# An attention block's projection on one core: the rotary sine products on VectorE, the normalisation on ScalarE

## The chip, the cores and the metric

The kernel runs on one core of one Trainium2 chip. The metric is the device time of one execution in microseconds (us), the median of the runs shown. The engines are TensorE (PE in the profile), VectorE (DVE), ScalarE (ACT), GpSimd (POOL) and SyncE (SP), which here only issues transfers.

## The reference

The input is a sequence of 4096 rows of 256 numbers in float32. A small vector gives six modulation vectors (two shifts, two scales, two gates). What is computed, cut to what matters here:

```
h = layernorm(x) * (1 + ca) + sa
q, k, v = h @ Wq.T, h @ Wk.T, h @ Wv.T         # 16 heads of 16
q = q * cos + rotate_every_two(q) * sin         # k the same way
x = x + ga * (causal_softmax(q k.T / 4) v) @ Wo.T
h = layernorm(x) * (1 + cb) + sb
x = x + gb * experts(h)                         # second norm, a mix, eight experts in turn
```

The change lies in the first two and a half of these lines: the first layer norm and the rotation of queries and keys.

## The kernel before, in words

There are four stages, each a block with one instruction list for each engine, and semaphores between the engines: the projection (`project_block`), the attention (`attend_block`, by far the longest), the mix (`mix_block`) and the experts. At the end of a block all engines meet. The change touches the projection alone.

The projection works through 8 chunks of 512 rows. Each chunk passes these steps:

- SP loads x (`load_x`, L396) and the table of cosine and sine (`load_cs`, L405), each in two buffers.
- VectorE forms mean and variance (`moments`, L494 and L498), four tiles of 128 rows each.
- GpSimd forms 1/sqrt(variance + eps) (`inverse_std`, L458 and L461), on 128x4 numbers.
- VectorE normalises to xn (`normalise`, L506), which has one buffer only.
- TensorE turns xn (L680); ScalarE adds shift and scale on the way out to hT (`modulate`, L619).
- TensorE multiplies by the weights of q and k (L693) and of v (L704). ScalarE takes qk out (`take_qk`, L629; one buffer) and v (`take_v`, L635). The even and the odd places of the heads are two halves, eo = 0 and 1, of 128x1024 each.
- VectorE multiplies qk by the cosine into rot (`by_cos`, L516), GpSimd by the sine into rest (`by_sin`, L471), and VectorE adds or subtracts them crosswise (`rotate`, L526).
- The result goes to memory in two parts that add up to it: ScalarE rounds it to p1 (`part1`, L646), VectorE takes the remainder as p2 (`cut`, L536), and SP stores each part in four transfers (`store`, L415) to parts_scratch, from which the attention loads.

Every engine has its own `slot` function, called for c = 0 to 8 (`slots`; 1 to 4 by a loop of two slots that runs twice), and works through its list strictly in order. "Slot c" means this call, "cos(c)" and the like the step for chunk c. In slot c before, VectorE does rotate(c-1), normalise(c+1), cos(c), moments(c+2), cut(c-1); ScalarE does p1(c-1), qk(c), hT(c+1), v(c); TensorE qk(c), turn(c+1), v(c); GpSimd sin(c), then inverse_std(c+2); SP the table for c+1, the stores of p1(c-1), x(c+3), the stores of p2(c-1). p1(c) waits until the stores of p1(c-1) have landed (`stored[0]`), cut(c) until those of p2(c-1) have (`stored[1]`). When slot 8 is done, VectorE prepares the modulation of later stages (`modulation`), and the block ends when the last store has landed.

Of the kernel before, what the change touches and what calls it, by code (L numbers as in the profile page):

```python
# [22 lines left out]
ACT = mybir.ActivationFunctionType  # L23
AX_X = mybir.AxisListType.X

P = 128
# [6 lines left out]
CW = 512  # L33
CHUNKS = S // CW
TILES = CW // P
HALF = D // P
# [275 lines left out]
def alone(engine, passed):  # L312

    engine.sem_inc(passed, 1)
# [11 lines left out]
def project_block(nc, sem, bank, ctx, a, v_all):  # L326
# [3 lines left out]
    def sb(name, shape, dt=F32):  # L330
        return ctx.enter_context(nc.sbuf_tensor(name, shape, dt))
# [14 lines left out]
    xs = sb("xs", [P, 2, TILES, D])  # L346
    stats = sb("stats", [P, 2, TILES, 6])
    mv = sb("mv", [P, 2, TILES, 2])
    var_e = sb("var_e", [P, 2, TILES])
    rstd = sb("rstd", [P, 2, TILES])  # L350
    xn = sb("xn", [P, TILES, D])
    hT = sb("hT", [P, 2, HALF, CW])
    cs = sb("cs", [P, 2, 2, CW])
# [12 lines left out]
    cs_in = [sem("cs_in0"), sem("cs_in1")]  # L366
    st_done, mv_done, var_done, rstd_done, xn_done = (sem("st_done"), sem("mv_done"), sem("var_done"),
                                                      sem("rstd_done"), sem("xn_done"))
    hT_ps, hT_ev = sem("hT_ps"), sem("hT_ev")
    qk_ps, qk_ev = sem("qk_ps"), sem("qk_ev")  # L370
    v_ps, v_ev = sem("v_ps"), sem("v_ev")
# [15 lines left out]
    with nc.Block() as block:  # L387
# [59 lines left out]
        @block.gpsimd  # L447
        def _(pool):
            nc.gpsimd.memset(half_neg[:, :], -0.5).then_inc(const_p, 1)
            nc.gpsimd.memset(ones[:, :], 1.0).then_inc(ones_set, 1)  # L450
            pool.wait_ge(const_p, 1)

            def inverse_std(i, off):
                pool.wait_ge(mv_done, TILES * (i * 2 + off + 1))
                if off >= 2:
                    pool.wait_ge(xn_done, TILES * (i * 2 + off - 1))
                alone(pool, passed_pool)
                nc.gpsimd.tensor_scalar(var_e[:, off % 2, :], mv[:, off % 2, :, 1], EPS, None, ALU.add)\  # L458
                    .then_inc(var_done, 1)
                pool.wait_ge(var_done, i * 2 + off + 1)  # L460
                nc.gpsimd.tensor_tensor(rstd[:, off % 2, :], var_e[:, off % 2, :], half_neg[:, :], ALU.pow)\  # L461
                    .then_inc(rstd_done, 1)

            def by_sin(i, off):
                par = off % 2
                pool.wait_ge(cs_in[par], 16 * (i + off // 2 + 1))
                if off:
                    pool.wait_ge(rot_done, 2 * (i * 2 + off - 1))
                for eo in range(2):
                    pool.wait_ge(qk_ev, 2 * (i * 2 + off) + eo + 1)  # L470
                    nc.gpsimd.tensor_tensor(rest[:, par, eo, :, :], qk[:, eo, :, :],  # L471
                                            cs[:, par, 1:2, :].broadcast_to([P, 2, CW]), ALU.mult)\
                        .then_inc(sin_done, 1)

            def slot(i, off):
                if off < CHUNKS:
                    by_sin(i, off)
                if off + 2 < CHUNKS:
                    inverse_std(i, off + 2)

            inverse_std(0, 0)
            nc.gpsimd.memset(v_all[:, :, :, :, HD:VW], 1.0).then_inc(const_p, 1)
            inverse_std(0, 1)
            slots(pool, slot)

        @block.vector
        def _(dve):
            begin(dve, p2_done)

            def moments(i, off):  # L490
                par = off % 2
                dve.wait_ge(x_in[par], 16 * (i + off // 2 + 1))
                for t in range(TILES):
                    nc.vector.bn_stats(stats[:, par, t, :], xs[:, par, t, :]).then_inc(st_done, 1)  # L494
                for t in range(TILES):
                    dve.wait_ge(st_done, TILES * (i * 2 + off) + t + 1)
                    alone(dve, passed_dve)
                    nc.vector.bn_aggr(mv[:, par, t, :], stats[:, par, t, :]).then_inc(mv_done, 1)  # L498

            def normalise(i, off):  # L500
                par = off % 2
                dve.wait_ge(rstd_done, i * 2 + off + 1)
                if off:
                    dve.wait_ge(hT_ps, HALF * (i * 2 + off))
                for t in range(TILES):
                    nc.vector.tensor_scalar(xn[:, t, :], xs[:, par, t, :], mv[:, par, t, 0:1],  # L506
                                            rstd[:, par, t:t + 1], ALU.subtract, ALU.mult).then_inc(xn_done, 1)

            def by_cos(i, off):
                par = off % 2  # L510
                dve.wait_ge(cs_in[par], 16 * (i + off // 2 + 1))
                if off:
                    dve.wait_ge(p2_done, FREE + 2 * (i * 2 + off - 1))
                for eo in range(2):
                    dve.wait_ge(qk_ev, 2 * (i * 2 + off) + eo + 1)
                    nc.vector.tensor_tensor(rot[:, par, eo, :, :], qk[:, eo, :, :],  # L516
                                            cs[:, par, 0:1, :].broadcast_to([P, 2, CW]), ALU.mult)\
                        .then_inc(cos_done, 1)

            def rotate(i, off):  # L520

# [53 lines left out]
            dve.wait_ge(silu_s, 2)  # L575
            nc.vector.tensor_tensor(c_silu[:, :], c_col[:, :], c_exp[:, :], ALU.mult).then_inc(silu_s, 1)
            moments(0, 0)
            normalise(0, 0)
            dve.wait_ge(mod_ps, 1)
            for k, plus in ((0, 0.0), (1, 1.0)):  # L580
                nc.vector.tensor_scalar(a["mod_col"][:, 2 * k:2 * k + 2], bank(QK_BANKS)[:, 2 * k:2 * k + 2], plus,
# [6 lines left out]

            def slot(i, off):
                if off:  # L590
                    rotate(i, off - 1)
                if off + 1 < CHUNKS:
                    normalise(i, off + 1)
                if off < CHUNKS:
                    by_cos(i, off)
                if off + 2 < CHUNKS:
                    moments(i, off + 2)
                if off:
                    cut(i, off - 1)

            moments(0, 1)
            slots(dve, slot)
# [4 lines left out]
        @block.scalar  # L607
        def _(act):
            act.wait_ge(c_in, 16)
            nc.scalar.activation(c_exp[:, :], c_col[:, :], ACT.Exp, scale=-1.0).then_inc(silu_e, 1)  # L610
            act.wait_ge(mod_ev, 2)

            def modulate(i, off):

                if off >= 2:
                    act.wait_ge(v_ps, TILES * (i * 2 + off - 1))
                for h in range(HALF):
                    act.wait_ge(hT_ps, HALF * (i * 2 + off) + h + 1)
                    nc.scalar.activation(hT[:, off % 2, h, :], bank(T_BANKS[h]), ACT.Identity,  # L619
                                         bias=a["mod_col"][:, h:h + 1], scale=a["mod_col"][:, 2 + h:3 + h])\  # L620
                        .then_inc(hT_ev, 1)

            def take_qk(i, off):
                for eo in range(2):
                    act.wait_ge(qk_ps, 2 * (i * 2 + off) + eo + 1)
                    if off:
                        act.wait_ge(cos_done, 2 * (i * 2 + off - 1) + eo + 1)
                        act.wait_ge(sin_done, 2 * (i * 2 + off - 1) + eo + 1)
                    nc.scalar.activation(qk[:, eo, :, :], bank(QK_BANKS + 2 * eo, 2).rearrange("p (b s) -> p b s", b=2),  # L629
                                         ACT.Copy).then_inc(qk_ev, 1)  # L630

            def take_v(i, off):
                for t in range(TILES):
                    act.wait_ge(v_ps, TILES * (i * 2 + off) + t - t % 2 + 2)
                    nc.scalar.activation(  # L635
                        v_all[:, :, bass.ds((i * 2 + off) * TILES + t, 1), :, 0:HD]
                        .rearrange("p g o j d -> p g (o j) d"),
                        bank(V_BANKS[t // 2])[:, (t % 2) * D:(t % 2 + 1) * D]
                        .rearrange("p (g j d) -> p g j d", g=QUADS, j=JH), ACT.Copy).then_inc(v_ev, 1)

            def part1(i, off):
                act.wait_ge(stored[0], FREE + 16 * STORES * (i * 2 + off))
                act.wait_ge(p2_done, FREE + 2 * (i * 2 + off))
                for eo in range(2):
                    act.wait_ge(rot_done, 2 * (i * 2 + off) + eo + 1)
                    nc.scalar.activation(pp[0][:, eo, :, :], rot[:, off % 2, eo, :, :], ACT.Copy).then_inc(p1_done, 1)  # L646

            def slot(i, off):
                if off:
                    part1(i, off - 1)  # L650
                if off < CHUNKS:
                    take_qk(i, off)
                if off + 1 < CHUNKS:
                    modulate(i, off + 1)
                if off < CHUNKS:
                    take_v(i, off)

            modulate(0, 0)
            slots(act, slot)

# [992 lines left out]
```

## Time and profile before

| | |
|---|---|
| median of 3 runs | 1940.51 us (1938.48 to 1942.52) |
| the profiled execution | 1937.66 us, its span 1935.8 us |
| busy over the span: TensorE, VectorE, ScalarE, GpSimd | 94%, 86%, 71%, 13% |
| attention's first instruction (SP) | 140.97 us after the span's start |
| mean granted TensorE clock | 0.964 of full |

The span is what the profile covers; the execution's own time is 1.9 us longer. A timeline row gives the start of a group of like instructions, the time from the start of its first to the end of its last, the line of the kernel, the operation and, in brackets, how long the engine sat idle before it and what ended that. Two instructions of one engine can overlap a little, since the next begins while the last one drains.

### The profile page before, as it was taken

The numbers are of one execution on the slowest core, as the hardware profiler recorded it, in microseconds if no ns is written. First come the engines' busy times: TensorE is split into PE (matmuls) and PEld (weight loads), VectorE is DVE, ScalarE is ACT, GpSimd is POOL, SyncE is SP. The second block draws the span as 40 slices with busy tenths as digits, with TensorE's granted clock in tenths as the row PEclk, the third lists the DMA queues.
The fourth block names the chain that finished last, engine by engine and source line by source line (L and its number), as shares of the span: only waits on it lengthen the run. The fifth ranks groups of instructions, "written<-read, shape, count | busy, mean of one in ns | idle before, by whom it ended". The sixth has DMA issues, their size and how long they took to land. (4 is left out here: it accounts for less than half of the span.)

```text
span 1935.8 us, 36806 instructions
## 1 busy us (share of the span) xinstructions
PE 1826.5 (94%) x13224; PEld 964.0 (50%) x13224; DVE 1659.9 (86%) x2905; ACT 1383.7 (71%) x2739; POOL 245.0 (13%) x219
## 2 busy tenths in 40 slices
PE   7847999999999999999999999999999997989998
PEld 4525444443545444354544445445444434758886
DVE  5977999999999999999899999999999902558886
ACT  3522666678787888878788888877888896765653
POOL 4730000000000000000000000000000002754442
PEclk9975899999999999999999999999999999999999
DMA  5863000000103000000300000010000003123330
GB/s 173 241 175 86 22 19 19 19 19 1 29 2 92 10 11 10 10 11 3 84 18 10 10 10 4 10 51 19 1 2 2 1 2 104 34 52 99 109 109 33
DMA packets 57516, 82.85 MB, mean 43 GB/s; under 512 B 9284, under 2 KB 31300, under 8 KB 57352
## 3 DMA queue, kind: packets, MB, share of 16 engines
q1 hardware_dynamic: 57352, 80.63, 14.8%
q8 instruction: 107, 1.75, 0.4%
q14 instruction: 57, 0.47, 0.1%
HBM read 58.19 MB, written 20.97 MB: 41 GB/s over the span
## 5 line engine op out<-in xcount | busy, mean ns | idle before, releaser
L968 DVE TENSOR_REDUCE mx<-banks 128x1 f32<-128x512 f32 (+3 forms) x2304 | 1316.5, 638 | 69.9 <-PE banks L876 49.2
L938 ACT ACTIVATE prob<-banks 128x512 f32<-128x512 f32 (+3 forms) x2304 | 1121.8, 587 | 255.6 <-PE banks L860 182.9
L876 PE MATMUL banks<-k_aug,q_aug 48*128 48x512 f32 (+3 forms) x2304 | 714.2, 441 | 36.0 <-POOL later_h L1006 29.9
L860 PE MATMUL banks<-q_aug,k_aug 52*128 52x512 f32 (+3 forms) x2304 | 717.4, 441 | 19.3 <-DMA q_aug<-small_rows 7.2
L860 PEld LDWEIGHTS banks<-q_aug,k_aug 52*128 52x128 f32 x2304 | 336.6, 189 | 511.4 <-ACT prob L938 406.4
L913 PE MATMUL banks<-prob,v_all 128*17 128x512 f32 (+3 forms) x4608 | 576.8, 573 | 0.3 <-ACT prob L938 0.3
L876 PEld LDWEIGHTS banks<-k_aug,q_aug 48*128 48x128 f32 x2304 | 339.6, 191 | 107.9 <-ACT prob L938 32.1
L1015 POOL CAST nm_p<-nm 128x16 fp32r<-128x16 f32 x32 | 6.8, 213 | 1381.0 <-DVE nm L974 1381.0
L913 PEld LDWEIGHTS banks<-prob,v_all 128*17 128x17 f32 x4608 | 76.8, 95 | 176.1 <-issue 136.9
L884 PEld LDWEIGHTS banks<-id_h,later_h 64*128 64x128 f32 x1024 | 133.9, 196 | 4.0
L867 PEld LDWEIGHTS banks<-later_h,id_h 64*128 64x128 f32 x1024 | 131.6, 192 | 4.5
L867 PE MATMUL banks<-later_h,id_h 64*128 64x128 f32 x1024 | 133.6, 257 | 0.0
L884 PE MATMUL banks<-id_h,later_h 64*128 64x128 f32 x1024 | 133.0, 260 | 0.0
L1532 DVE TENSOR_TENSOR hid_lo<-hid,hid_hi 128x512 fp32r<-128x512 f32 x64 | 56.6, 914 | 17.8 <-ACT hid_hi L1470 16.8
L945 ACT ACTIVATE small_rows<-banks 8x512 f32<-8x512 f32 x32 | 18.6, 580 | 72.2 <-PE banks L893 72.2
L982 DVE RECIPROCAL l_inv<-banks 128x16 f32<-128x16 f32 x32 | 7.9, 247 | 71.4 <-PE banks L901 71.4
L693 PE MATMUL banks<-hT,w_qk 128*128 128x512 f32 x128 | 58.1, 608 | 1.9 <-ACT hT L619 1.9
L1470 ACT ACTIVATE w_hi<-w_s 128x1024 fp32r<-128x1024 f32 x28 | 28.1, 1051 | 41.9 <-PE banks L1361 41.9
L471 POOL TENSOR_TENSOR rest<-qk,cs 128x1024 f32<-128x1024 f32 x16 | 53.6, 3368 | 31.2 <-ACT qk L629 31.2
L1361 PE MATMUL banks<-xe_hi,w_hi 128*128 128x512 f32 x128 | 50.5, 395 | 3.0 <-PEq L1089 3.0
L1361 PE MATMUL banks<-hid_lo,w_hi 128*128 128x512 f32 x128 | 51.0, 398 | 0.0
L1495 ACT ACTIVATE hid<-banks,b_s 128x512 f32<-128x512 f32 x64 | 44.0, 688 | 9.5 <-PE banks L1361 5.5
(119 smaller groups left out, 1441.9 us busy)
## 6 DMA issues: line engine op xcount, KB each, us to landing
parts_scratch<-p SPq DMA_DIRECT2D x64, 256.0 KB, 4.2
w_s<-in_w SPq DMA_DIRECT2D x16, 1024.0 KB, 5.5
xs<-in_x SPq DMA_DIRECT2D x16, 512.0 KB, 4.5
q_aug<-parts_scratch SPq DMA_DIRECT2D x64, 128.0 KB, 2.5
k_aug<-parts_scratch SPq DMA_DIRECT2D x64, 128.0 KB
cs<-in_rope SPq DMA_DIRECT2D x8, 512.0 KB, 5.8
q_aug<-parts_scratch SPq DMA_DIRECT2D x64, 64.0 KB, 2.6
k_aug<-parts_scratch SPq DMA_DIRECT2D x64, 64.0 KB
```

The lines of the kernel that those rows point to most:

```text
L471: nc.gpsimd.tensor_tensor(rest[:, par, eo, :, :], qk[:, eo, :, :], cs[:, par, 1:2, :].broadcast_to([P, 2, CW]), ALU.mult)\
L693: mm = nc.tensor.matmul(bank(QK_BANKS + 2 * eo + b), w_qk[:, h, eo, b, :], hT[:, off % 2, h, :], start=(h == 0), stop=(h == HALF - 1))
L860: mm = nc.tensor.matmul(bank(to)[:, q0:CW], keys, q_aug[rows, n % QRING, b, q0:CW], start=True, stop=True)
L867: mm = nc.tensor.matmul(bank(to)[:, q0:q0 + P], id_h[tile, half, :], later_h[tile, half, :], start=False, stop=True, skip_group_check=True)
L876: mm = nc.tensor.matmul(bank(to)[:, 0:width], q_aug[rows, n % QRING, b, t * P:(t + 1) * P], k_aug[rows, b, key_slot(n, kc)[0], 0:width], s ...
L884: mm = nc.tensor.matmul(bank(to)[:, t * P:width], later_h[tile, half, :], id_h[tile, half, :], start=False, stop=True, skip_group_check=True)
L913: mm = nc.tensor.matmul(pv[32 * j:32 * j + VW, q0:CW], v_all[:, g, kb, j, :], prob[:, s % PROBS, j, q0:CW], start=(kb == 0), stop=(s == LA ...
L938: nc.scalar.activation(prob[:, s % PROBS, j, q0:CW], bank(from_bank)[:, q0:CW], ACT.Exp, scale=float(HD) ** -0.5).then_inc(act_read, 1)
L968: nc.vector.tensor_reduce(mx[:, n % QRING, r, b, t, kc:kc + 1], bank(from_bank)[:, 0:unit_width(i)], AX_X, ALU.max).then_inc(dve_read, 1)
L1361: mm = nc.tensor.matmul(out, lhs(p), rhs(q), start=start and n == 0, stop=stop and n == len(PASSES) - 1)
L1495: nc.scalar.activation(hid[:, k % HB, :], bank(k % HB), ACT.Gelu, bias=b1_s[:, off % 2, k:k + 1]).then_inc(h_act, 1)
L1532: nc.vector.tensor_tensor(hid_p[1][:, k, :], hid[:, k % HB, :], hid_p[0][:, k, :].bitcast(F32), ALU.subtract).then_inc(h_lo, 1)
```

## The change

The sine products move from GpSimd to VectorE, right behind the cosine's and written with the same operands. The normalisation moves from VectorE to ScalarE: where VectorE computed (x - mean) * rstd, ScalarE now computes x * rstd + shift with shift = -mean * rstd, and GpSimd forms that shift with two more instructions on 128x4 numbers. In slot c VectorE now does cut(c-1), cos(c), sin(c), rotate(c), moments(c+2). ScalarE has normalise(c+1) at the head of slot c. VectorE's aggregates also wait for an earlier shift.

```diff
@@ gpsimd @@
                 nc.gpsimd.tensor_tensor(rstd[:, off % 2, :], var_e[:, off % 2, :], half_neg[:, :], ALU.pow)\
                     .then_inc(rstd_done, 1)
-            def by_sin(i, off):
...
+                nc.gpsimd.tensor_scalar(mean_n[:, off % 2, :], mv[:, off % 2, :, 0], -1.0, None, ALU.mult)\
+                    .then_inc(mean_done, 1)
+                pool.wait_ge(rstd_done, i * 2 + off + 1)
+                pool.wait_ge(mean_done, i * 2 + off + 1)
+                nc.gpsimd.tensor_tensor(shift[:, off % 2, :], mean_n[:, off % 2, :], rstd[:, off % 2, :], ALU.mult)\
+                    .then_inc(shift_done, 1)
             def slot(i, off):
-                if off < CHUNKS:
-                    by_sin(i, off)
@@ vector @@
                     dve.wait_ge(st_done, TILES * (i * 2 + off) + t + 1)
+                    if t == 0 and off >= 2:
+                        dve.wait_ge(shift_done, i * 2 + off - 1)
-            def normalise(i, off):
...
+            def by_sin(i, off):
+                par = off % 2
+                for eo in range(2):
+                    nc.vector.tensor_tensor(rest[:, par, eo, :, :], qk[:, eo, :, :],
+                                            cs[:, par, 1:2, :].broadcast_to([P, 2, CW]), ALU.mult)\
+                        .then_inc(sin_done, 1)
             moments(0, 0)
-            normalise(0, 0)
             def slot(i, off):
                 if off:
-                    rotate(i, off - 1)
-                if off + 1 < CHUNKS:
-                    normalise(i, off + 1)
+                    cut(i, off - 1)
                 if off < CHUNKS:
                     by_cos(i, off)
+                    by_sin(i, off)
+                    rotate(i, off)
                 if off + 2 < CHUNKS:
                     moments(i, off + 2)
-                if off:
-                    cut(i, off - 1)
@@ scalar @@
-            act.wait_ge(mod_ev, 2)
+            def normalise(i, off):
+                par = off % 2
+                act.wait_ge(shift_done, i * 2 + off + 1)
+                if off:
+                    act.wait_ge(hT_ps, HALF * (i * 2 + off))
+                for t in range(TILES):
+                    nc.scalar.activation(xn[:, t, :], xs[:, par, t, :], ACT.Identity, bias=shift[:, par, t:t + 1],
+                                         scale=rstd[:, par, t:t + 1]).then_inc(xn_done, 1)
             def slot(i, off):
+                if off + 1 < CHUNKS:
+                    normalise(i, off + 1)
                 if off:
                     part1(i, off - 1)
+            normalise(0, 0)
+            act.wait_ge(mod_ev, 2)
             modulate(0, 0)
```

VectorE's list before, slot 5 and the head of slot 6. In the names, an arrow points from what is read to what is written; a name in the brackets is a semaphore, p1_done that of p1, stored1 that of the stores of p2.

```order
L526 TENSOR_TENSOR rot<-rot,rest 128x1024 [waits cos_done,sin_done]
L526 TENSOR_TENSOR rot<-rot,rest 128x1024
L506 TENSOR_SCALAR xn<-xs,mv,rstd 128x256 [waits hT_ps,rstd_done]
L506 TENSOR_SCALAR xn<-xs,mv,rstd 128x256 x3
L516 TENSOR_TENSOR rot<-qk,cs 128x1024 [waits qk_ev,p2_done,cs_in1]
L516 TENSOR_TENSOR rot<-qk,cs 128x1024 [waits qk_ev]
L494 BN_STATS stats<-xs 128x6 [waits x_in1]
L494 BN_STATS stats<-xs 128x6 x3
L498 BN_AGGR mv<-stats 128x2 [waits st_done] x4
L536 TENSOR_TENSOR p<-rot,p 128x1024 [waits p1_done,stored1,rot_done]
L536 TENSOR_TENSOR p<-rot,p 128x1024 [waits p1_done]
L526 TENSOR_TENSOR rot<-rot,rest 128x1024 [waits cos_done,sin_done]
```

And now, VectorE's slot 5 and the head of slot 6:

```order
L532 TENSOR_TENSOR p<-rot,p 128x1024 [waits p1_done,stored1,rot_done]
L532 TENSOR_TENSOR p<-rot,p 128x1024 [waits p1_done]
L505 TENSOR_TENSOR rot<-qk,cs 128x1024 [waits qk_ev,p2_done,cs_in1]
L505 TENSOR_TENSOR rot<-qk,cs 128x1024 [waits qk_ev]
L512 TENSOR_TENSOR rest<-qk,cs 128x1024 x2
L522 TENSOR_TENSOR rot<-rot,rest 128x1024 [waits cos_done,sin_done]
L522 TENSOR_TENSOR rot<-rot,rest 128x1024
L490 BN_STATS stats<-xs 128x6 [waits x_in1]
L490 BN_STATS stats<-xs 128x6 x3
L496 BN_AGGR mv<-stats 128x2 [waits st_done,shift_done]
L496 BN_AGGR mv<-stats 128x2 [waits st_done] x3
L532 TENSOR_TENSOR p<-rot,p 128x1024 [waits p1_done,stored1,rot_done]
```

The remainder p2 (`p<-rot,p`) has moved from the end of slot c to its head, the rotation from the head to behind the products, normalisation is gone, and the moments are the last of the slot, with the next slot's cut and its wait for p1_done right behind them.

ScalarE's list before, slot 5 and the head of slot 6 (p is p1 here):

```order
L646 ACTIVATE p<-rot 128x1024 [waits rot_done,p2_done,stored0]
L646 ACTIVATE p<-rot 128x1024 [waits rot_done]
L629 ACTIVATE qk<-banks 128x1024 [waits sin_done,cos_done,qk_ps] x2
L619 ACTIVATE hT<-banks,mod_col 128x512 [waits hT_ps,v_ps]
L619 ACTIVATE hT<-banks,mod_col 128x512 [waits hT_ps]
L635 ACTIVATE v_all<-banks 128x4x4x16 [waits v_ps] x4
L646 ACTIVATE p<-rot 128x1024 [waits rot_done,p2_done,stored0]
```

And now, the same place on ScalarE:

```order
L611 ACTIVATE xn<-xs,shift,rstd 128x256 [waits hT_ps,shift_done]
L611 ACTIVATE xn<-xs,shift,rstd 128x256 x3
L647 ACTIVATE p<-rot 128x1024 [waits rot_done,p2_done,stored0]
L647 ACTIVATE p<-rot 128x1024 [waits rot_done]
L630 ACTIVATE qk<-banks 128x1024 [waits sin_done,cos_done,qk_ps] x2
L620 ACTIVATE hT<-banks,mod_col 128x512 [waits hT_ps,v_ps]
L620 ACTIVATE hT<-banks,mod_col 128x512 [waits hT_ps]
L636 ACTIVATE v_all<-banks 128x4x4x16 [waits v_ps] x4
L611 ACTIVATE xn<-xs,shift,rstd 128x256 [waits hT_ps,shift_done]
```

Four instructions that write xn stand at the head of each slot, ahead of p1, and wait for shift_done, which GpSimd gives.

## Rows read from the trace of the kernel before

**Rows 1.** Stretches: us; busy PE, PEld, DVE, ACT, POOL (count); clock, DMA share, GB/s.

```profile
31.11:42.31 11.20, 11.20 (x42) 6.91 (x40) 7.93 (x17) 6.71 (x10) 8.80 (x5) 1.00 0.63 162
62.46:75.72 13.26, 11.41 (x42) 6.82 (x41) 12.50 (x18) 6.59 (x11) 9.72 (x4) 1.00 0.86 237
```

**Rows 2.** Timeline of VectorE: start us, us, line, operation, count, [idle before, releaser].

```profile
58.08 2.35 DVE L526 TENSOR_TENSOR rot<-rot,rest 128x1024 f32<-128x1024 f32 x2
60.35 1.37 DVE L506 TENSOR_SCALAR xn<-xs,mv,rstd 128x256 f32<-128x256 f32 x4
62.46 4.52 DVE L516 TENSOR_TENSOR rot<-qk,cs 128x1024 f32<-128x1024 f32 x2 [0.74 <-ACT qk L629]
66.91 1.39 DVE L494 BATCH_NORM_STATS2 stats<-xs 128x6 f32<-128x256 f32 x4
68.65 2.77 DVE L536 TENSOR_TENSOR p<-rot,p 128x1024 fp32r<-128x1024 f32 x2
...
115.79 4.51 DVE L516 TENSOR_TENSOR rot<-qk,cs 128x1024 f32<-128x1024 f32 x2 [2.13 <-ACT qk L629]
```

**Rows 3.** Timeline of ScalarE, one settled slot.

```profile
59.38 2.13 ACT L646 ACTIVATE p<-rot 128x1024 fp32r<-128x1024 f32 x2 [4.62 <-DVE rot L526]
61.42 1.92 ACT L629 ACTIVATE qk<-banks 128x1024 f32<-128x1024 f32 x2
63.23 1.45 ACT L619 ACTIVATE hT<-banks,mod_col 128x512 f32<-128x512 f32 x2
```

**Rows 4.** Single lines: duration ns min/median/max, first and last start us.

```profile
L516 DVE TENSOR_TENSOR rot<-qk,cs x16: 1224/1226/3379, 24.7 to 116.9; 128x1024 f32<-128x1024 f32 x16
L471 POOL TENSOR_TENSOR rest<-qk,cs x16: 3322/3388/3397, 24.7 to 119.2; 128x1024 f32<-128x1024 f32 x16
L1306 POOL TENSOR_TENSOR h<-h,mod_bc x8: 2349/2369/2377, 1636.1 to 1706.9; 128x1024 f32<-128x1024 f32 x8
```

**Rows 5.** Timeline of GpSimd and ScalarE in the mix stage.

```profile
1638.57 0.23 POOL L1280 TENSOR_SCALAR var_e<-mv 128x4 f32<-128x4 f32 x1
...
1640.27 0.20 POOL L1289 TENSOR_TENSOR shift<-mean_n,rstd 128x4 f32<-128x4 f32 x1
...
1640.50 2.07 ACT L1173 ACTIVATE xn<-x,shift,rstd 128x256 f32<-128x256 f32 x4 [4.02 <-POOL shift L1289]
```

**Rows 6.** Timeline of all engines, the start.

```profile
6.74 0.41 DVE L498 BATCH_NORM_AGGREGATE mv<-stats 128x2 f32<-128x6 f32 x4
7.41 0.23 POOL L458 TENSOR_SCALAR var_e<-mv 128x4 f32<-128x4 f32 x1 [6.44 <-DVE mv L498]
...
8.80 2.03 DVE L506 TENSOR_SCALAR xn<-xs,mv,rstd 128x256 f32<-128x256 f32 x4 [1.65 <-POOL rstd L461]
...
28.04 1.23 DVE L516 TENSOR_TENSOR rot<-qk,cs 128x1024 f32<-128x1024 f32 x1 [2.14 <-ACT qk L629]
```

**Rows 7.** Timeline of TensorE, settled slots.

```profile
66.16 7.03 PE L693 MATMUL banks<-hT,w_qk 128*128 128x512 f32 x16
75.04 1.09 PE L680 MATMUL banks<-id_f,xn 128*128 128x128 f32 x8 [1.85 <-DVE xn L506]
```

**Rows 8.** Timelines of VectorE and SP; the page's DMA issues (us to landing).

```profile
131.56 2.36 DVE L536 TENSOR_TENSOR p<-rot,p 128x1024 fp32r<-128x1024 f32 x2 [4.56 <-DMA parts_scratch<-p]
...
71.66 3.30 SPq L415 DMA_DIRECT2D parts_scratch<-p  x4
...
140.97 0.35 SPq L797 DMA_DIRECT2D small_rows<-in_ownrows  x1
...
parts_scratch<-p SPq DMA_DIRECT2D x64, 256.0 KB, 4.2
```

**Rows 9.** TensorE in the mix stage: timeline, then a stretch (columns as Rows 1).

```profile
1631.13 3.72 PE L1135 MATMUL banks<-wo_g,oT 128*128 128x256 f32 x16 [3.24 <-ACT oT L1181]
1644.60 1.97 PE L1117 MATMUL banks<-id_f,xn 128*128 128x128 f32 x8 [4.34 <-ACT xn L1173]
...
1640.00:1650.00 10.00, 5.66 (x27) 5.41 (x26) 4.75 (x22) 7.39 (x13) 8.79 (x15) 0.66 0.21 52
```

More of the change, by code:

```diff
@@ L350, in project_block @@
     rstd = sb("rstd", [P, 2, TILES])
+    mean_n = sb("mean_n", [P, 2, TILES])
+    shift = sb("shift", [P, 2, TILES])
     xn = sb("xn", [P, TILES, D])
@@ L368, in project_block @@
                                                       sem("rstd_done"), sem("xn_done"))
+    mean_done, shift_done = sem("mean_done"), sem("shift_done")
     hT_ps, hT_ev = sem("hT_ps"), sem("hT_ev")
@@ L462, in inverse_std @@
                     .then_inc(rstd_done, 1)
-            def by_sin(i, off):
-                par = off % 2
-                pool.wait_ge(cs_in[par], 16 * (i + off // 2 + 1))
-                if off:
[L468 to L473, printed above, removed]
+                nc.gpsimd.tensor_scalar(mean_n[:, off % 2, :], mv[:, off % 2, :, 0], -1.0, None, ALU.mult)\
[4 more added lines that the diff above has]
+                    .then_inc(shift_done, 1)
             def slot(i, off):
-                if off < CHUNKS:
-                    by_sin(i, off)
                 if off + 2 < CHUNKS:
@@ L496, in moments @@
                     dve.wait_ge(st_done, TILES * (i * 2 + off) + t + 1)
+                    if t == 0 and off >= 2:
+                        dve.wait_ge(shift_done, i * 2 + off - 1)
                     alone(dve, passed_dve)
                     nc.vector.bn_aggr(mv[:, par, t, :], stats[:, par, t, :]).then_inc(mv_done, 1)
-            def normalise(i, off):
[L501 to L507, printed above, removed]
             def by_cos(i, off):
@@ L590, in slot @@
                 if off:
-                    rotate(i, off - 1)
-                if off + 1 < CHUNKS:
-                    normalise(i, off + 1)
+                    cut(i, off - 1)
                 if off < CHUNKS:
                     by_cos(i, off)
+                    by_sin(i, off)
+                    rotate(i, off)
                 if off + 2 < CHUNKS:
                     moments(i, off + 2)
-                if off:
-                    cut(i, off - 1)
             moments(0, 1)
```

## The prediction

> **What bounds the kernel now.** The chain of waits that ended last is 11% TensorE and says nothing of this edit, so I read the projection stage instead: the 141 us before the attention block starts. First the busy time by stretch. In the early slot from 31.11 to 42.31 us TensorE is busy 11.20 of 11.20 us; from 62.46 to 75.72 one slot takes 13.26 us and TensorE has idle time, VectorE is busy 12.50, ScalarE 6.59, GpSimd 9.72, and the transfers 0.86 of it, that is 11.4 us [rows 1]. So a settled slot is 2.1 us longer than TensorE's own work, and no engine is full.
>
> Second, VectorE's timeline through one settled slot [rows 2]. From start to start: rotate 58.08 to 60.35 (2.27), normalise plus a wait of 0.74 for ScalarE's qk to 62.46 (2.11), cosine to 66.91 (4.45), moments to 68.65 (1.74), cut to 71.34 (2.69). The sum is 13.26, and the pattern returns: the cosine of five slots later starts at 115.79, 13.3 a slot. Third, ScalarE [rows 3]: it sits 4.62 us waiting for the rotation, then p1 (2.13), qk (1.92), hT (1.45). The loop of before is thus: VectorE's rotate, ScalarE's p1 and qk beside VectorE's normalise, then the cosine.
>
> Fourth, why the cosine pair takes 4.45 us: its 16 instructions have a median of 1226 ns and a maximum of 3379 ns, while GpSimd's sine products take about 3388 ns each and the same shape on GpSimd, in a later stage, 2369 ns [rows 4]. The second cosine product waits for a GpSimd product to end. Of two tensor_tensor instructions of this shape with no such company (the rotation) start to start is 2.27 for the pair [rows 2].
>
> **The change, part by part.** *Sine to VectorE.* It adds a pair at 2.27 us and lets the cosine pair fall from 4.45 to 2.27: together 4.54 against 4.45, break-even on VectorE. The bounds for the cosine pair are 2.27 (the rotation, nearest in kind and free of GpSimd) and 4.45 (as now). I take 2.27, because GpSimd keeps only four instructions of 128x4 per chunk. The Trainium skill (SBUF — State Buffer, section "Who interferes with whom") says that a VectorE instruction with two SBUF inputs and a GpSimd instruction that reads SBUF exclude one another for the whole instruction; by that rule the 3379 ns are a wait and vanish with the products, and if it did not hold the slot would keep another 2.2 us.
>
> *Normalise to ScalarE.* VectorE loses 4 instructions. ScalarE gains 4 per chunk; the mix stage does the same operation on the same shape with the same operands: 2.07 us for four [rows 5]. GpSimd gets two small instructions more per chunk; in the mix stage var_e starts at 1638.57, shift ends at 1640.47 (four instructions, other order, 1.90 us in all) and ScalarE starts 0.03 later [rows 5].
>
> *VectorE's slot now:* cut 2.27, cosine 2.27, sine 2.27, rotate 2.27, moments 1.74 = 10.82 us. Cut was 2.69; the 0.42 above 2.27 fell beside GpSimd's small instructions [rows 2], which now run while VectorE idles.
>
> *The new wait.* This decides it. VectorE opens slot c+1 with cut(c), which needs p1(c). On ScalarE p1(c) now stands behind normalise(c+2). That needs shift(c+2) from GpSimd, which needs the last aggregate of moments(c+2): VectorE's last instruction of slot c. So between the last aggregate and the first cut everything is in series, though the rotation that p1 needs was ready 1.7 us before the aggregate: 0.26 from aggregate to GpSimd (7.15 to 7.41 [rows 6]), 1.90 GpSimd, 0.03 and 2.0 for ScalarE's four (of the 2.07, as the next instruction starts while the last one drains), 1.06 the first p1 (half of 2.13), 0.05 back to VectorE. That is 5.3 us. Queued behind the waiting cut on VectorE is the whole slot; behind normalise on ScalarE are p1, qk and hT. The second p1 and the two qk end at 6.3, 7.3 and 8.2, before the second cut, the first cosine (7.6) and the second cosine (8.7) want them, so they cost nothing.
>
> Period: 10.82 + 5.3 = 16.1 us against 13.26.
>
> *TensorE* after a last aggregate at 0: xn there at 4.25, transposes to 5.3 (1.09 [rows 7]), values to some 8.7 (3.3 to 3.6: a slot's 11.20 less the other two), then the next qk from 9.7 (hT(c+2) follows ScalarE's qk at 8.2) to 16.7 (7.03 [rows 7]). ScalarE wants it at 16.1 + 6.3 = 22.4: 5.7 us spare. *Transfers:* 11.4 us of work in 16.1. SP's queue: the cosine table's and x's loads are asked for a slot ahead, as now. All at nothing, hidden by VectorE's loop.
>
> *Start.* xn(0) ends at 7.41 + 1.90 + 0.03 + 2.07 = 11.41 where it ended at 8.80 + 2.03 = 10.83 [rows 6]; TensorE goes in order, so everything up to the second cosine product of chunk 0 moves from 28.04 to 28.6. Then that product 1.13, sine 2.27, rotate 2.27, moments 1.74: last aggregate at 36.0.
>
> *Sum.* Six bubbles (before slots 1 to 6, since moments(7) is in slot 5) 31.8; five slots of 10.82 are 54.1; slot 6 without moments 9.1: rotation of chunk 6 ends at 131.0. Slot 7 has no bubble (nothing is left to normalise): 9.1, to 140.1. Its cut(6) ends at 133.3; p1(6) ended at 132.1. SP then issues p1's four stores and p2's four at 0.82 each (3.30 for four [rows 8]); the last starts near 137.8 and lands 4.2 later, at 142.0. cut(7) waits for that, as it did at 131.56 for "DMA parts_scratch<-p" [rows 8]. The tail behind cut(7) is the same 9.41 us (131.56 to 140.97): attention starts at 151.3 instead of 140.97, **10.3 us later**. The attention, mix and expert stages are as before.
>
> The profiled execution took 1937.66 us (span 1935.8), 2.85 below the median of 1940.51. Against its own time: 1948.0. Carried to the median: **1950.8 us**.
>
> **The rivals.** *A, faster:* the place is the head of VectorE's slot. If ScalarE reaches p1(c) without waiting for shift(c+2), the slot falls to what the transfers or TensorE need, 11.4. Price: six slots by 13.3 - 11.4 = 11.4, and about 6 at the end, where the cosine of chunk 7 to its cut took 15.8 us (115.79 to 131.56) and would take some 10; about 1923. For it: TensorE did run at 11.20 a slot [rows 1] and VectorE needs only 10.82. Against: the order of both queues. It decides at a bubble of 5.3 - 10.3/6 = 3.6 us; below that the change gains. 0.05.
>
> *B, within the noise:* GpSimd's part (0.26 + 1.90) is somehow under VectorE's work, the bubble is 3.1 us: 6 x 2.2 = 13.2 off the sum, 1937.6. Against: the aggregates stand last in the slot. 0.06.
>
> *C, TensorE's clock.* It now gets a gap of 16.7 to 20.4 us, 3.7 us in each slot. In the mix stage the sixteen matmuls behind a gap of 3.24 took 3.72 us, the pace of the values here; behind one of 4.34 eight transposes took 1.97 us instead of 1.09, and the granted clock of that stretch was 0.66, between its levels of 1.2 and 2.4 GHz [rows 7, 9]. If it fell for a few us only, transposes and values would take 5 us more, which the 5.7 spare cover. If a whole slot ran at 1.2 GHz, TensorE's 11.2 would become 22.4: 6.3 over the period, and over five to six slots about +35: 1986. The Trainium skill (TensorE: Matmul & The Clock Gate, section "HAM oscillation — how this bites in real kernels") has waits between bursts of matmuls make each burst start at the low clock, which is a rule against this change; the bursts here run 7 us, so I hold the low clock to be short. 0.04.
>
> *D, the change does not relieve VectorE:* the cosine and sine pairs still take 4.45 together with the cover gone (some other cause than GpSimd): 2.2 more in seven or eight slots, about +16: 1967. Against: only the instructions beside GpSimd products are long [rows 4]. 0.04.
>
> **Numbers.** The forecast (5.3 us bubble, six times) has 0.81. Within 0.2% is 3.9 us, about what a measurement of this kernel can tell from no change. Bounds inside the forecast: the bubble by 0.5 either way, times six, is 3.0; the store wait before cut(7) 1.5; the shown runs differ by 2 from their median. Together about 7 each way at the most: 1943.5 to 1958. A lies below, C and D above. Slower by over 0.2%: nearly all of the forecast, C and D, 0.88. Same: B and the forecast's lower edge, 0.07. Faster: 0.05.
>
> **What would show it.** In the new profile: VectorE idle before the first p2 cut of slots 1 to 6 by 5 us, released by ScalarE's p1; ScalarE idle before xn, released by GpSimd's shift; a settled slot of 16.1 us; all VectorE products near 1.22 us, none of 3.4; attention's first load at 151. I am wrong if the slot is under 14 us, if VectorE's cosine pair stays near 4.4, or if TensorE's qk matmuls take 14 us a chunk.

## The result, and the profile after

The changed kernel took 1962.89 us in the median of 4 runs (1961.78 to 1965.48), the kernel before 1939.52 (4 runs): a ratio of 1.0118 with the 95% interval [1.0089, 1.0147]. Two later comparisons gave 1.0092 [1.0056, 1.0128] and 1.0098 [1.0063, 1.0134]. So the change costs 18 to 23 us. The forecast was 1950.8, up to 1958.0: the right sign, about half the size. The profiled execution took 1962.55 us, its span is 1960.8.

VectorE's timeline after shows slots 2 to 3 and two cuts at the end (columns as in [rows 2]):

```profile
58.46 2.36 DVE L532 TENSOR_TENSOR p<-rot,p 128x1024 fp32r<-128x1024 f32 x2 [5.56 <-ACT p L647]
60.74 2.35 DVE L505 TENSOR_TENSOR rot<-qk,cs 128x1024 f32<-128x1024 f32 x2
63.01 2.35 DVE L512 TENSOR_TENSOR rest<-qk,cs 128x1024 f32<-128x1024 f32 x2
65.40 2.36 DVE L522 TENSOR_TENSOR rot<-rot,rest 128x1024 f32<-128x1024 f32 x2
67.68 1.40 DVE L490 BATCH_NORM_STATS2 stats<-xs 128x6 f32<-128x256 f32 x4
68.99 0.41 DVE L496 BATCH_NORM_AGGREGATE mv<-stats 128x2 f32<-128x6 f32 x4
74.89 2.36 DVE L532 TENSOR_TENSOR p<-rot,p 128x1024 fp32r<-128x1024 f32 x2 [5.48 <-ACT p L647]
...
135.83 2.36 DVE L532 TENSOR_TENSOR p<-rot,p 128x1024 fp32r<-128x1024 f32 x2 [2.30 <-DMA parts_scratch<-p]
...
145.38 2.36 DVE L532 TENSOR_TENSOR p<-rot,p 128x1024 fp32r<-128x1024 f32 x2 [0.26 <-DMA parts_scratch<-p]
```

The pattern answers to [rows 2]. Cut, cosine, sine, rotation and moments follow one another from 58.46 to 69.40 without a gap, 10.94 us; then VectorE idles until 74.89, 5.49 us, and what ends it is ScalarE's p1. The slot is 16.43 us, where it was 13.26. The last two cuts wait for the landing of stores, 2.30 and 0.26 us. No product is long any more, as the single lines show against [rows 4] (duration ns min/median/max):

```profile
L505 DVE TENSOR_TENSOR rot<-qk,cs x16: 1216/1219/1226, 25.7 to 139.2; 128x1024 f32<-128x1024 f32 x16
L512 DVE TENSOR_TENSOR rest<-qk,cs x16: 1217/1219/1221, 30.2 to 141.5; 128x1024 f32<-128x1024 f32 x16
```

GpSimd's timeline in the idle stretch:

```profile
69.69 0.23 POOL L461 TENSOR_SCALAR var_e<-mv 128x4 f32<-128x4 f32 x1 [14.47 <-DVE mv L496]
...
71.51 0.20 POOL L470 TENSOR_TENSOR shift<-mean_n,rstd 128x4 f32<-128x4 f32 x1 [0.15 <-POOL mean_n L466]
```

and ScalarE's, against [rows 3]:

```profile
71.84 2.07 ACT L611 ACTIVATE xn<-xs,shift,rstd 128x256 f32<-128x256 f32 x4 [7.57 <-POOL shift L470]
73.82 1.99 ACT L647 ACTIVATE p<-rot 128x1024 fp32r<-128x1024 f32 x2
75.71 1.91 ACT L630 ACTIVATE qk<-banks 128x1024 f32<-128x1024 f32 x2
```

The series is seen whole: last aggregate at 69.40, GpSimd from 69.69 to 71.71, ScalarE's normalisation at 71.84, p1 at 73.82, cut at 74.89. ScalarE waited 7.57 us for the shift and p1 stood behind it, though the rotation p1 reads had ended at 67.76.

TensorE's timeline, against [rows 7]:

```profile
57.46 1.97 PE L685 MATMUL banks<-id_f,xn 128*128 128x128 f32 x8 [4.17 <-ACT xn L611]
59.22 4.26 PE L709 MATMUL banks<-w_v,hT 128*128 128x256 f32 x16
63.32 7.03 PE L698 MATMUL banks<-hT,w_qk 128*128 128x512 f32 x16
...
106.81 1.09 PE L685 MATMUL banks<-id_f,xn 128*128 128x128 f32 x8 [3.32 <-ACT xn L611]
```

It waits 4.17 us for xn, and the transposes then take 1.97 us instead of 1.09 (106.81, behind a gap of 3.32, at the full clock).

SP's timeline at the end, against [rows 8]:

```profile
125.12 28.81 SPq L418 DMA_DIRECT2D parts_scratch<-p  x24
157.51 0.36 SPq L802 DMA_DIRECT2D small_rows<-in_ownrows  x1
```

The last 24 stores are issued from 125.12 to 153.93, and attention starts at 157.51 instead of 140.97: 16.5 us later. The span grew by 25.0. The other 8.5 us lie behind the start of attention. Busy time by stretch (columns as in [rows 1]) shows one slot of the projection, and everything from the start of attention to the end; after:

```profile
58.46:74.89 16.43, 12.81 (x42) 8.03 (x41) 10.91 (x16) 8.25 (x15) 1.71 (x4) 0.92 0.71 192
...
157.51:1960.80 1803.29, 1732.66 (x12864) 902.83 (x12864) 1555.32 (x2739) 1328.58 (x2657) 170.27 (x180) 0.96 0.11 30
```

and before, from the start of attention to the end:

```profile
140.97:1935.80 1794.83, 1724.59 (x12864) 900.75 (x12864) 1554.33 (x2739) 1329.19 (x2657) 170.22 (x180) 0.97 0.11 31
```

The work is the same (the counts agree), TensorE is busy 8.1 us longer and its mean clock there is 0.96 instead of 0.97; the busy time of VectorE, ScalarE and GpSimd moved by 1 us or less.

### The profile page after: what moved, and what is told of

Its sections match the earlier page's. It is cut to its first block and busy times, and to the rows that moved or that the text cites. A ratio compares the mean times of both kernels' runs of the same rounds, so it can differ in the third digit from the quotient of the medians.

```text
span 1960.8 us, 36812 instructions
## 1 busy us (share of the span) xinstructions
PE 1843.4 (94%) x13224; PEld 971.9 (50%) x13224; DVE 1648.7 (84%) x2889; ACT 1397.7 (71%) x2771; POOL 185.3 (9%) x219
## 3 DMA queue, kind: packets, MB, share of 16 engines
q1 hardware_dynamic: 57352, 80.63, 14.3%
## 5 line engine op out<-in xcount | busy, mean ns | idle before, releaser
L865 PE MATMUL banks<-q_aug,k_aug 52*128 52x512 f32 (+3 forms) x2304 | 718.6, 442 | 20.5 <-DMA q_aug<-small_rows 7.6
L611 ACT ACTIVATE xn<-xs,shift,rstd 128x256 f32<-128x256 f32 x32 | 16.6, 588 | 53.8 <-POOL shift L470 53.8
```

Of the source, the lines that this page charges most:

```text
L865: mm = nc.tensor.matmul(bank(to)[:, q0:CW], keys, q_aug[rows, n % QRING, b, q0:CW], start=True, stop=True)
```

## The experiments

**Theory.** The slots are long because ScalarE's p1(c) stands behind normalise(c+2), and that behind GpSimd and VectorE's last aggregate. **Rivals:** the slots are full of work; only one part of the change hurts; landing, or SP's queue, holds the end. For the us behind the start of attention: chance falls of TensorE's clock (P), something that comes each time (S), or a short idle of TensorE ahead of attention (G).

All runs side by side. "Beyond" is the profile's span less the start of attention, "idle" how long TensorE sat idle ahead of its first matmul of attention, "clock" the mean granted clock of the whole span in that profile. The ratio is to the kernel before on the same chip.

| run | attention starts | beyond | idle | clock | ratio [95%] |
|---|---|---|---|---|---|
| before | 140.97 | 1794.8 | 29.91 | 0.964 | |
| before_again | 142.19 | 1792.5 | 28.76 | 0.966 | |
| after | 157.51 | 1803.3 | 21.04 | 0.959 | 1.0118 [1.0089, 1.0147] |
| after_again | 156.94 | 1799.3 | 23.34 | 0.958 | |
| after_third | 157.18 | 1806.1 | 23.47 | 0.956 | 1.0092 [1.0056, 1.0128] |
| after_fourth | 158.81 | 1801.1 | 23.05 | 0.956 | 1.0098 [1.0063, 1.0134] |
| moments_first | 132.90 | 1797.8 | 23.29 | 0.963 | 0.9945 [0.9923, 0.9966] |
| p1_first | 150.82 | 1792.7 | 20.55 | 0.967 | 1.0082 [1.0051, 1.0113] |
| sine_only | 140.05 | 1791.2 | 26.86 | 0.968 | 0.9975 [0.9957, 0.9994] |
| norm_only | 161.67 | 1792.3 | 30.49 | 0.963 | 1.0083 [1.0053, 1.0114] |
| after_p2two | 156.81 | 1804.8 | 21.11 | 0.955 | 1.0102 [1.0069, 1.0135] |
| x_last | 130.19 | 1800.7 | 23.48 | 0.961 | 0.9955 [0.9930, 0.9981] |
| xl_p2two | 127.92 | 1793.3 | 21.80 | 0.966 | 0.9943 [0.9919, 0.9966] |
| late_start | 159.18 | 1793.2 | 47.42 | 0.962 | 1.0068 [1.0041, 1.0094] |
| after_late | 174.02 | 1792.3 | 38.62 | 0.958 | 1.0139 [1.0104, 1.0173] |
| pe_filler | 141.45 | 1795.4 | 11.29 | 0.968 | 0.9999 [0.9975, 1.0022] |

**moments_first**: the changed kernel, one block of VectorE's slot moved.

```diff
                 if off:
                     cut(i, off - 1)
+                if off + 2 < CHUNKS:
+                    moments(i, off + 2)
                 if off < CHUNKS:
                     by_cos(i, off)
                     by_sin(i, off)
                     rotate(i, off)
-                if off + 2 < CHUNKS:
-                    moments(i, off + 2)
```

> The changed kernel with VectorE's moments(c+2) ahead of cos(c) instead of behind rotate(c). Theory (the new wait is the series aggregate, GpSimd, normalise, p1, cut): GpSimd's 2.2 us and normalise's 2.0 now run under the products, the idle time before cut falls from 5.5 us to under 1.5, a slot from 16.45 to 11.5 to 12.5 us (then TensorE's 11.2, the transfers' 11.4 or the stores' landing set it), attention starts at 130 to 136 us instead of 157.5. Total 1925 to 1937. Rival (the slots are long because ScalarE or the transfers have too much work): slots stay at 15 us or more.

VectorE's cuts in its timeline:

```profile
75.87 2.36 DVE L532 TENSOR_TENSOR p<-rot,p 128x1024 fp32r<-128x1024 f32 x2 [2.37 <-DMA parts_scratch<-p]
...
87.78 2.36 DVE L532 TENSOR_TENSOR p<-rot,p 128x1024 fp32r<-128x1024 f32 x2 [0.85 <-ACT p L647]
...
99.62 2.36 DVE L532 TENSOR_TENSOR p<-rot,p 128x1024 fp32r<-128x1024 f32 x2 [0.85 <-ACT p L647]
...
111.36 2.36 DVE L532 TENSOR_TENSOR p<-rot,p 128x1024 fp32r<-128x1024 f32 x2 [2.43 <-DMA parts_scratch<-p]
```

The idle time before cut fell from 5.5 to 0.85 us where p1 ends it; the slots are 11.9 and 11.8 us (75.87 to 87.78 to 99.62) where it does. Where the stores' landing ends it the wait is 2.4 to 3.2, and two of the six slots were thereby longer than expected, 13.5 and 14.3 us. Attention starts at 132.90, 24.6 us earlier than in the changed kernel from moving eight instructions a chunk, and 8.1 before the kernel before. The theory holds, the rival falls: the same work fits in slots of 12.5 us in the mean.

**p1_first**: ScalarE's p1(c-1) ahead of normalise(c+1).

```diff
-                if off + 1 < CHUNKS:
-                    normalise(i, off + 1)
                 if off:
                     part1(i, off - 1)
+                if off + 1 < CHUNKS:
+                    normalise(i, off + 1)
```

> The changed kernel with ScalarE's p1(c-1) ahead of normalise(c+1). Theory (p1 waits only because it stands behind normalise, which waits for GpSimd's shift): cut follows the moments at once (idle under 0.5 us instead of 5.5); the wait then stands before cos, which needs qk behind normalise: 0.5 + 2.2 (or up to 4.5, since GpSimd now runs beside cut) + 2.0 + 1.0 from the last aggregate, less the cut's 2.3. A slot of 14 to 16 us, attention starts at 143 to 155 instead of 157.5. Rival (the slot is set by work): 16.4 as before.

VectorE's timeline:

```profile
67.72 2.36 DVE L532 TENSOR_TENSOR p<-rot,p 128x1024 fp32r<-128x1024 f32 x2 [0.55 <-issue]
73.67 2.36 DVE L505 TENSOR_TENSOR rot<-qk,cs 128x1024 f32<-128x1024 f32 x2 [3.58 <-ACT qk L630]
```

Cut follows the moments after 0.55 us or less; now the cosine waits 3.58 for qk (4.70 in other slots), which is behind normalise. The slot is 15.2 to 15.9 us from cosine to cosine, start 150.82. The wait moved to the next step that stands behind normalise, as expected.

**sine_only**: the kernel before with only the sine moved, right behind the cosine.

```diff
             def slot(i, off):
-                if off < CHUNKS:
-                    by_sin(i, off)
...
                 if off < CHUNKS:
                     by_cos(i, off)
+                    by_sin(i, off)
```

> The kernel before with the sine on VectorE behind the cosine, and nothing else moved. Theory (the cosine pair took 4.45 us because it shared time with GpSimd's products; alone it takes 2.27, so the sine costs nothing): slot 12.6 to 13.4 us against 13.26, no VectorE product near 3.4 us, attention starts at 136 to 142, total within 5 us of before. Rival (the pair stays slow): slot 15.5, attention at 155.

VectorE's timeline:

```profile
65.35 2.36 DVE L503 TENSOR_TENSOR rot<-qk,cs 128x1024 f32<-128x1024 f32 x2 [0.74 <-ACT qk L624]
67.63 2.35 DVE L510 TENSOR_TENSOR rest<-qk,cs 128x1024 f32<-128x1024 f32 x2
69.90 1.40 DVE L481 BATCH_NORM_STATS2 stats<-xs 128x6 f32<-128x256 f32 x4
...
78.31 2.36 DVE L503 TENSOR_TENSOR rot<-qk,cs 128x1024 f32<-128x1024 f32 x2 [0.74 <-ACT qk L624]
```

The slot is 12.96 against 13.26, cosine and sine together 4.55 (65.35 to 69.90) against the cosine's 4.45 alone. The sine on VectorE is free, and a little better (0.9975): the time was lost to the company of GpSimd's products.

**norm_only**: the kernel before with the normalisation on ScalarE at the head of its slot and the shift from GpSimd, as in the change, the sine still on GpSimd, VectorE's order otherwise kept.

```diff
                 if off:
                     rotate(i, off - 1)
-                if off + 1 < CHUNKS:
-                    normalise(i, off + 1)
...
             def slot(i, off):
+                if off + 1 < CHUNKS:
+                    normalise(i, off + 1)
                 if off:
                     part1(i, off - 1)
```

> The kernel before with the normalisation on ScalarE at the head of its slot and shift from GpSimd, the sine still on GpSimd and VectorE's order as before. Theory (normalise ahead of p1 makes ScalarE wait for shift, which here stands behind 6.7 us of sine products): slot 15 to 17 us, attention at 155 to 165, total +12 to +25 over before. Rival (only the new order of VectorE hurts): slot 13.3, total as before.

GpSimd's, ScalarE's and VectorE's timelines:

```profile
57.90 6.68 POOL L480 TENSOR_TENSOR rest<-qk,cs 128x1024 f32<-128x1024 f32 x2 [5.07 <-ACT qk L636]
```

```profile
69.25 2.07 ACT L617 ACTIVATE xn<-xs,shift,rstd 128x256 f32<-128x256 f32 x4 [6.08 <-POOL shift L470]
71.23 1.99 ACT L653 ACTIVATE p<-rot 128x1024 fp32r<-128x1024 f32 x2
```

```profile
74.16 4.51 DVE L518 TENSOR_TENSOR rot<-qk,cs 128x1024 f32<-128x1024 f32 x2 [5.09 <-ACT qk L636]
```

ScalarE waits 6.08 for the shift, p1 follows, and VectorE's cosine waits 5.09 for qk. The slot is 16.3, attention starts at 161.67. The timed ratio of 1.0083 is +16 us, inside the expectation. So normalise ahead of p1 does harm in VectorE's old order too, if the shift comes late: here it comes late because GpSimd forms it behind 6.68 us of sine products, in the changed kernel because the aggregates stand last on VectorE.

**after_p2two**: a second buffer for p2 (`p2_b`), the store and the cut take turns between them, and cut(c) waits for the stores of chunk c-2.

```diff
+    p2b = [pp[1], sb("p2_b", [P, 2, 2, CW], F32R)]
...
-                dve.wait_ge(stored[1], FREE + 16 * STORES * (i * 2 + off))
+                if off:
+                    dve.wait_ge(stored[1], FREE + 16 * STORES * (i * 2 + off - 1))
...
-                    nc.vector.tensor_tensor(pp[1][:, eo, :, :], rot[:, par, eo, :, :], pp[0][:, eo, :, :].bitcast(F32),
+                    nc.vector.tensor_tensor(p2b[par][:, eo, :, :], rot[:, par, eo, :, :], pp[0][:, eo, :, :].bitcast(F32),
```

> The changed kernel with a second buffer for p2, so that cut(c) waits for the stores of chunk c-2 and not c-1. The two waits on landing (2.30 before cut(6), 0.26 before cut(7)) vanish. Theory (landing holds the end): attention starts 2.5 us earlier, 155.0. Rival (SP's queue of eight stores, 3.3 us for four, holds the end): start of attention moves by under 1 us.

VectorE's, TensorE's and SP's timelines:

```profile
133.71 2.36 DVE L535 TENSOR_TENSOR p<-rot,p 128x1024 fp32r<-128x1024 f32 x2 [0.17 <-DMA parts_scratch<-p_b]
135.99 1.22 DVE L507 TENSOR_TENSOR rot<-qk,cs 128x1024 f32<-128x1024 f32 x1
138.50 1.23 DVE L507 TENSOR_TENSOR rot<-qk,cs 128x1024 f32<-128x1024 f32 x1 [1.29 <-ACT qk L633]
...
144.56 2.36 DVE L535 TENSOR_TENSOR p_b<-rot,p 128x1024 fp32r<-128x1024 f32 x2 [0.17 <-DMA parts_scratch<-p]
```

```profile
124.98 5.56 PE L712 MATMUL banks<-w_v,hT 128*128 128x256 f32 x16
...
137.24 3.62 PE L712 MATMUL banks<-w_v,hT 128*128 128x256 f32 x16
```

```profile
134.72 14.12 SPq L419 DMA_DIRECT2D parts_scratch<-p  x12
148.96 4.24 SPq L419 DMA_DIRECT2D parts_scratch<-p_b  x4
156.81 0.35 SPq L805 DMA_DIRECT2D small_rows<-in_ownrows  x1
```

The 2.30 before cut(6) went to 0.17, but the start of attention moved by 0.7, less than the same kernel's profiles differ (156.94 to 158.81). The last of SP's stores is put out by 153.2 instead of 153.9. Of the two expectations it was the rival's number that came, but not for the rival's reason. The second cosine product now waits 1.29 for qk, which came late from TensorE: the value matmuls ahead of it had taken 5.56 us at a fallen clock, against 3.62 at the full one. So cut(7) began only 0.82 earlier (144.56 against 145.38), and the start of attention followed it by 0.7. The run shows that the buffer alone does not help; whether SP's issues would hold the end if VectorE came 2.5 us earlier it does not show.

**x_last** and **xl_p2two**: moments_first with SP's `load_x` behind the stores of p2, then also with the second p2 buffer.

```diff
                 if off:
                     store(i, off - 1, 0)
+                if off:
+                    store(i, off - 1, 1)
                 if off + 3 < CHUNKS:
                     load_x(i, off + 3)
-                if off:
-                    store(i, off - 1, 1)
```

> moments_first with SP's load of x behind the stores of p2 instead of ahead of them. In moments_first cut waited 2.4 us for the stores of p2 in three of its slots, and the load of x stands 0.9 us ahead of them. Theory: those waits shrink by 0.9 each, attention starts at 130 to 132.5 us instead of 133.0. Rival (the transfers themselves are full): start unchanged.

> x_last with a second buffer for p2. The waits on landing before cut go; what is left of the slot is VectorE's 10.94 and 0.85 for p1, 11.8 us, near TensorE's 11.2 and the transfers' 11.4. Attention starts at 126 to 131 us. Rival (SP's issue and the transfers set the end, as the same buffer showed in the changed kernel): start within 1 us of x_last.

Starts at 130.19 and 127.92, both inside the expectation. In x_last two of the three long waits for landing fell to 0.99 and 1.06 us, more than the 0.9 expected of each; the third stayed at 2.44, in a slot in which no x is loaded. xl_p2two is 2.3 earlier than x_last, so here the buffer did a little. Timed, all three versions are 0.45 to 0.57% below the kernel before and can't be told from one another. They beat both kernels.

**The rest, behind the start of attention.** after_again, after_third and after_fourth are the changed kernel, before_again is the kernel before; late_start adds to the kernel before, on VectorE:

```diff
             modulation()
+            for n in range(16):
+                if n:
+                    dve.wait_ge(idle_done, n)
+                nc.vector.tensor_tensor(rest[:, n % 2, 0, :, :], qk[:, 0, :, :],
+                                        cs[:, 0, 0:1, :].broadcast_to([P, 2, CW]), ALU.mult).then_inc(idle_done, 1)
+            dve.wait_ge(idle_done, 16)
```

> The kernel before with 16 idle-work products on VectorE behind the last modulation, so that attention starts some 16.5 us later and nothing else changes; what they compute is not used. The changed kernel's attention started 16.5 us late but the total is 23 to 25 us longer. Theory P (the rest is the clock of TensorE falling at other moments in attention, by where its changes happen to lie): total +16.5 with a scatter of several us, clock falls at other times than before. Rival S (a later start or a longer idle TensorE makes attention longer each time): total +22 or more.

> The changed kernel, once more. Theory P: projection to the start of attention again 157.5 within 0.3 us; from there to the end differs from 1803.3 by some us, with the clock's falls in other places. Rival S: the later part is again 1803 within 1 us, with the falls after the same tasks.

> The kernel before, once more. Start of attention again at 141.0 within 0.3 us. Theory P: from there to the end differs by some us from 1794.8. Rival S: 1795 within 1 us.

> The changed kernel, timed in five rounds. Attention starts at 157.2 to 157.8 us, some 15.5 later than before. Theory P (behind the projection the time differs by chance, with the moments at which TensorE's clock falls): total +12 to +22 over before, attention in this profile anywhere from 1475 to 1488 us. Rival S (the change itself lengthens the later stages by 6 to 9 us): total +22 to +27, attention 1481 us or more, mix 110.

late_start starts attention at 159.18, later than the changed kernel, yet its beyond is 1793.2, that of the kernel before: lateness alone costs nothing further. Timed it was +13 us, less than the 18 by which it started late. The start itself scattered more than the 0.3 us that I had expected: 140.97 and 142.19 for the kernel before, 156.94 to 158.81 for the changed one. The changed kernel's beyond scatters from 1799.3 to 1806.1, so rival S in its strict form (1803 within 1 us each time) falls; but all four of its profiles lie above both of before.

> The changed kernel with the same 16 idle-work products on VectorE behind the last modulation as late_start had (what they compute is not used), so that TensorE idles some 38 to 40 us ahead of attention instead of 21 to 24. Theory G (a short idle of TensorE ahead of attention goes with a longer attention): total 10 to 13 over before plus the later start, that is attention and mix together near 1586 as in the kernel before, some 5 us less beyond the start than the changed kernel has. Rival P (chance): attention alone anywhere from 1475 to 1490 us, and the mean time beyond the start of attention is not lower than that of the changed kernel.

> The kernel before with 20 more matmuls of 128x512 at the end of TensorE's list of the projection, into a bank that nothing reads, so that TensorE idles some 21 us ahead of attention instead of 30; VectorE, ScalarE and the stores end when they did. Theory G: start of attention unchanged at 141 to 142.5, total +4 to +8 over before. Rival P: total within 3 us of before.

> The changed kernel, five more rounds. Attention starts at 157.2 to 157.8. Theory G: attention 1480 us or more again, total +19 to +24. Rival P: attention may be as short as 1476; with the three profiles so far all at 1480.8 or more this would be the first.

after_late is the changed kernel with late_start's lines. pe_filler is the kernel before with these at the end of TensorE's list:

```diff
             mod_columns(((2, 3), (3, 4)))
+            pe.wait_ge(v_ev, TILES * CHUNKS)
+            for n in range(20):
+                nc.tensor.matmul(bank(V_BANKS[0]), w_qk[:, 0, 0, 0, :], hT[:, 0, 0, :], start=True, stop=True)
```

The first matmul of attention in before, after and pe_filler:

```profile
151.55 0.48 PE L876 MATMUL banks<-k_aug,q_aug 48*128 48x128 f32 x2 [29.91 <-POOL later_h L1006]
...
166.94 0.47 PE L881 MATMUL banks<-k_aug,q_aug 48*128 48x128 f32 x2 [21.04 <-POOL later_h L1011]
...
150.69 0.47 PE L879 MATMUL banks<-k_aug,q_aug 48*128 48x128 f32 x2 [11.29 <-POOL later_h L1009]
```

With the longer idle (38.62) the changed kernel's beyond is 1792.3, as G has it, and timed it is +27 us for a start 32 us late, so the excess is gone there too. pe_filler is unchanged (0.9999), against G's +4 to +8, but it missed its condition: 21 us of idle were meant and 11.29 came, so it tests a shorter idle than any other run has. The table sorts the rest: six profiles idle 26.9 us or more and have a beyond of 1791.2 to 1794.8; nine idle 20.5 to 23.5, and seven of these lie at 1797.8 to 1806.1. The two others are xl_p2two and p1_first; the profiled execution of p1_first took 1945.25 us, its fastest, and by its median of 1955.02 it is 16 us over for a start 9 late. Behind the start of attention the mean clock is 0.96 in those seven and 0.97 in the other nine. So G is neither shown nor excluded: the long beyond goes with an idle of 20.5 to 23.5 us and a lower clock, but no run set that idle in the kernel before.

## Why the prediction was wrong

*The wait of VectorE's cut, right.* Its place, its releasers and its size: 5.3 forecast, 5.4 to 5.6 measured in the six slots. *VectorE's work,* 10.82 forecast, 10.94 measured; products at 1.22 us, rival D fell. *Start,* 36.0 forecast, 36.55 measured. These small errors sum to 2.5 us by the end of the rotation of chunk 6 (131.0 forecast, 133.5 measured).

*The end of the projection, mis-sized.* "Slot 7 has no bubble: 9.1" left out that cut(6) meets the wait for the stores of p2(5), 2.30 us, as soon as no bubble gives them time; I had asked it of cut(7) alone. And "The tail behind cut(7) is the same 9.41 us" was wrong: it is 12.13. In the kernel before, SP had put out the stores of p1(7) while cut(7) waited 4.56 us for the landing of p2(6). Now cut(7) ends at 147.74, and SP, busy with p1(7)'s stores until near 149.5, issues p2(7)'s behind them. SP puts these out from 149.69 to 153.93. Together +0.9 and +2.7. So the projection is 16.5 us longer (157.51), and the term was 10.3. By itself that would have given 1957.0, still inside the range.

*"The attention, mix and expert stages are as before", wrong for this kernel's executions.* In the profile they are 8.5 us longer (four profiles of the changed kernel have a beyond of 1802.4 in the mean, against 1793.7 for two of before). The timed ratios, +18 to +23 us, less the 16 by which the start moved, leave 2 to 7. This is what took the time out of the range. What goes with it is TensorE's granted clock behind the start of attention, 0.96 against 0.97. The mean over the whole span says less, as it holds the projection too: after_late has 0.958 and a beyond of 1792.3. Why the clock fell oftener in the changed kernel stays open. The late start did not bring it in the kernel before (late_start); the short idle of TensorE ahead of attention fits most profiles, but was not set by itself; and chance has a share, as the changed kernel alone differs by 6.8 us from profile to profile. I had also carried the forecast with no allowance for that scatter but 2 us.

*The rivals.* A, that the change would gain, needed ScalarE to reach p1 without the shift; moments_first shows that it is true of the work and false of the order. C happened in its mild form: a gap of 4.17 and transposes at the low clock, about what was forecast as hidden. The slot of 16.43 us at a mean clock of 0.92 still ended on VectorE's wait for p1, so it was hidden there; in after_p2two it came out with 1.29 us. The Trainium skill (TensorE: Matmul & The Clock Gate, section "HAM oscillation — how this bites in real kernels") ties the low clock to long waits, not to every wait between bursts, as I had it. The trace agrees: the burst at 57.46, behind 4.17 us, began at the low clock, that at 106.81, behind 3.32, did not.

*A slip in the reading.* The cosine at 115.79 is four slots behind the one at 62.46, not five; the 13.3 us a slot are right.

## What to carry to other kernels

When a step changes engine, follow what stands behind it in the new engine's queue: here a step for the chunk after next was put ahead of a step of this chunk, and tied both engines in series. When a producer is last in one queue and its consumer first in another, move the producer up before judging the split. Size the end of a pipeline by its own list, transfers included: waits that a steady slot hides return in the slots that have less to do.

## What the runs showed of the hardware

VectorE's and GpSimd's products of 128x1024 from two inputs in SBUF do not share time but wait: one on VectorE takes 1.22 us alone and 3.38 behind a GpSimd product, and four on VectorE cost the same as two beside GpSimd. The Trainium skill (SBUF — State Buffer, section "Who interferes with whom") describes such an exclusive hold for the length of an instruction; sine_only agrees, 4.55 us for four products against 4.45 for two.

Four scaled and shifted copies of 128x256 from SBUF took ScalarE 2.07 us and VectorE 1.37 [rows 2].

Executions of one kernel scatter by more than I had allowed: the kernel before took 1930.19 to 1955.49 us in one comparison of 24 runs.
